# Four w2 slabs in a ring, two Gram banks, decode steps moved, and a split last tile in a post-LN block

## The diff under test

The w2 high and low parts keep four slabs instead of eight, so the first matrix of two blocks (b = 3 and 4) has its band in two pieces, and each of their 24 matmuls becomes two. The room that comes free holds x of groups 1 and 2, whose loads wait for nothing; only group 3 waits for the staging buffers. Gram products alternate between two banks. Of the decode steps, 19 instead of 14 stand in the early stage, 16 instead of 21 in the mix of groups 1 to 3, 37 instead of 40 in the first sweep and 32 instead of 29 in the second. Three turns move, that of block 6 into the second sweep. The last tile's second half is made as two quarters in two banks, its row statistics by bn_stats and bn_aggr on VectorE instead of sums and a square pass, and it is normalised and stored by halves.

```diff
-    EARLY_STEPS = {3: 1, 4: 2, 5: 2, 6: 2, 7: 2, 8: 2, 9: 3}
-    UNIT_STEPS = [0 if n % 8 == 2 else 1 for n in range(KB * (GROUPS - 1))]
-    FIRST_STEPS = [3 - n % 2 for n in range(TILES)]
-    SECOND_STEPS = [2 if n % 5 < 4 else 1 for n in range(TILES)]
+    EARLY_STEPS = {2: 1, 3: 2, 4: 3, 5: 3, 6: 3, 7: 3, 8: 2, 9: 2}
+    UNIT_STEPS = [1 if n % 3 else 0 for n in range(KB * (GROUPS - 1))]
+    FIRST_STEPS = [3 if n % 3 == 2 else 2 for n in range(TILES)]
+    SECOND_STEPS = [3] * 5 + [2] * 8 + [1, 0, 0]
-    TURN_IN_MIX = {(1, 6): 0, (3, 4): 1}
-    TURN_IN_FIRST = {4: 2, 9: 3, 15: 4}
-    TURN_IN_SECOND = {5: 5}
+    TURN_IN_MIX = {(3, 3): 1, (1, 1): 0}
+    TURN_IN_FIRST = {4: 2, 10: 3, 15: 4}
+    TURN_IN_SECOND = {4: 5, 10: 6}
-        w1_stage = at("w1_stage", 16, [2, KB, P], f32)
-        w2_stage = at("w2_stage", 24, [2, KB, P], f32)
-        w2_lo = at("w2_lo", 32, [KB, KB, P], f32r)
-        w2_hi = at("w2_hi", 64, [KB, KB, P], f32r)
+        w1_stage = at("w1_stage", 48, [2, KB, P], f32)
+        w2_stage = at("w2_stage", 56, [2, KB, P], f32)
+        w2_lo = at("w2_lo", 80, [SLABS, KB, P], f32r)
+        w2_hi = at("w2_hi", 64, [SLABS, KB, P], f32r)
...
-            sp.wait_ge(w1_lo_made, KB)
-            sp.wait_ge(w2_lo_made, KB)
-            for r in range(PAIRS):
-                load_x(1, r)
-            sp.wait_ge(mix_made, KB)
-            for g in range(2, GROUPS):
+            for g in range(1, GROUPS):
+                if g == GROUPS - 1:
+                    sp.wait_ge(w1_lo_made, KB)
+                    sp.wait_ge(w2_lo_made, KB)
                 for r in range(PAIRS):
                     load_x(g, r)
...
+                wrap = min(end, (first // SLABS + 1) * SLABS)
+                runs = [(first, wrap)] + ([(wrap, end)] if wrap < end else [])
...
-                    nc.tensor.matmul(bank, hi, w2_hi[:, first:end, d, :], start=d == 0, stop=False)
-                    nc.tensor.matmul(bank, hi, w2_lo[:, first:end, d, :], start=False, stop=False)
-                    last = nc.tensor.matmul(bank, lo, w2_hi[:, first:end, d, :], start=False, stop=d == KB - 1)
+                    for n, (w1_part, w2_part) in enumerate(((hi, w2_hi), (hi, w2_lo), (lo, w2_hi))):
+                        for a, e in runs:
...
-                if j:
-                    pe.wait_ge(squares_read, j)
+                if j >= 2:
+                    pe.wait_ge(squares_read, j - 1)
...
-            turn(LAST_PAIR)
             for j in range(4):
...
+                elif j == LAST:
+                    pe.wait_ge(biased, 2 * (j - 4) + 2)
+                    linear_part(j, 2, 1).then_inc(last_done, 1)
+                    pe.wait_ge(biased, 2 * (j - 3) + 2)
+                    linear_part(j, 3, 1, (j + 1) % 4).then_inc(last_done, 1)
...
             def make_w2_hi(t):
                 act.wait_ge(w2_loaded[t % 2], 16 * (t // 2 + 1))
-                nc.scalar.activation(w2_hi[:, t, :, :], ...)
+                if t >= SLABS:
+                    act.wait_ge(mix_made, t - SLABS + 2)
+                nc.scalar.activation(w2_hi[:, t % SLABS, :, :], ...)
...
-            for j in range(TILES):
+            for j in range(LAST):
                 add_bias(j, 0)
                 if j:
                     normalise2(j - 1)
...
                 add_bias(j, 1)
...
-            normalise2(TILES - 1)
+            last_part(0)
+            normalise2(LAST - 1)
+            collect_flag()
+            last_part(1)
+            last_part(2)
+            dve.wait_ge(last_counted, 4)
+            nc.vector.bn_aggr(moments[:, :], counts[:, :, :].rearrange("p a b -> p (a b)")).then_inc(last_moments, 1)
...
+            normalise_last()
```

More of the change, by code:

```diff
@@ L30, in post_ln_block @@
     BAND = 3
+    SLABS = 4
     WARM_UP = 9
@@ L37, in post_ln_block @@
     LAST_PAIR = KB - 2
+    LAST = TILES - 1
     LATE = (LAST_PAIR - 2, LAST_PAIR, LAST_PAIR + 1)
@@ L95, in post_ln_block @@
         cols = at("cols", 206.125, [19, TILES], f32)
+        counts = at("counts", 207.5625, [4, 6], f32)
+        moments = at("moments", 207.6875, [2], f32)
         flag = at("flag", 207.5, [1], i32)
@@ L126, in post_ln_block @@
         eye = eye2[:, P:2 * P]
-        FIRST_BANKS, MIX_BANKS, TURN_BANK, GRAM_BANK, SUM_BANK = (2, 3, 4), (0, 1, 2, 3), 5, 4, 7
+        FIRST_BANKS, MIX_BANKS, TURN_BANK, GRAM_BANKS, SUM_BANK = (2, 3, 4), (0, 1, 2, 3), 5, (4, 7), 7
         def mix_bank(n):
@@ L160, in post_ln_block @@
         normed = sem("normed")
+        last_done, last_biased, last_counted, last_moments, last_var = (
+            sem(n) for n in ("last_done", "last_biased", "last_counted", "last_moments", "last_var"))
+        last_rstd, last_normed, last_stored = (sem(n) for n in ("last_rstd", "last_normed", "last_stored"))
         stored = [sem(f"stored{s}") for s in range(4)]
@@ L283, in _ @@
                     reload(j + 4)
+            for h in range(2):
+                half = slice(h * HALF, (h + 1) * HALF)
+                sp.wait_ge(last_normed, h + 1)
+                sp.dma_start(out[LAST * P:, half], rows[:, LAST % 4, half]).then_inc(last_stored, 16)
             sp.wait_ge(flag_made, 1)
@@ L287, in _ @@
             for s in range(4):
-                sp.wait_ge(stored[s], 16 * (TILES // 4))
+                sp.wait_ge(stored[s], 16 * (TILES // 4 - (s == LAST % 4)))
+            sp.wait_ge(last_stored, 32)
             with nc.sync.If(wanted > 0):
@@ L336, in make_mix @@
                 first, end = band_of(b)
-                n = end - first
-                bank = acc[:, b % 2, 0:n * P].rearrange("p (t c) -> p t c", c=P)
+                wrap = min(end, (first // SLABS + 1) * SLABS)
+                runs = [(first, wrap)] + ([(wrap, end)] if wrap < end else [])
                 if b >= 2:
@@ L344, in make_mix @@
                     hi, lo = w1_hi[:, b % 2, d, :], w1_lo[:, b % 2, d, :]
-                    nc.tensor.matmul(bank, hi, w2_hi[:, first:end, d, :], start=d == 0, stop=False)
-                    nc.tensor.matmul(bank, hi, w2_lo[:, first:end, d, :], start=False, stop=False)
-                    last = nc.tensor.matmul(bank, lo, w2_hi[:, first:end, d, :], start=False, stop=d == KB - 1)
+                    for n, (w1_part, w2_part) in enumerate(((hi, w2_hi), (hi, w2_lo), (lo, w2_hi))):
+                        for a, e in runs:
+                            bank = acc[:, b % 2, (a - first) * P:(e - first) * P].rearrange("p (t c) -> p t c", c=P)
+                            slot = a % SLABS
+                            last = nc.tensor.matmul(bank, w1_part, w2_part[:, slot:slot + e - a, d, :],
+                                                    start=(d, n, a) == (0, 0, first), stop=(d, n, e) == (KB - 1, 2, end))
                 last.then_inc(mix_made, 1)
@@ L394, in _, with squares @@
                         turn(TURN_IN_MIX[g, t])
-            def squares(hi, gram_of):
+            def squares(bank, hi, gram_of):
                 for k in range(KB):
-                    last = nc.tensor.matmul(acc[:, GRAM_BANK, 0:2 * P].rearrange("p (a c) -> p a c", c=P), hi(k),
+                    last = nc.tensor.matmul(acc[:, bank, 0:2 * P].rearrange("p (a c) -> p a c", c=P), hi(k),
                                             gram_of(k), start=k == 0, stop=k == KB - 1)
@@ L405, in tile_squares @@
                 pe.wait_ge(z_lo_made, PAIRS * (g + 1))
-                if j:
-                    pe.wait_ge(squares_read, j)
-                squares(lambda k: zz[:, 1, g, k, cut], lambda k: zz[:, :, g, k, cut]).then_inc(gram_done, 1)
+                if j >= 2:
+                    pe.wait_ge(squares_read, j - 1)
+                squares(GRAM_BANKS[j % 2], lambda k: zz[:, 1, g, k, cut], lambda k: zz[:, :, g, k, cut]).then_inc(gram_done, 1)
             def linear(bank, hi_of, lo_of, weights):
@@ L416, in linear, with linear_part @@
                 return last
-            def linear_part(j, first, count):
+            def linear_part(j, first, count, in_bank=None):
                 g, c = divmod(j, PER_GROUP)
@@ L423, in linear_part @@
                     end += WIDE - QUARTER
-                bank = acc[:, j % 4, at_:end]
+                bank = acc[:, j % 4 if in_bank is None else in_bank, at_:end]
                 if count == 1:
@@ L470, in _ @@
             pe.wait_ge(bad_made, 1)
-            nc.tensor.matmul(acc[0:1, GRAM_BANK, 0:1], any_bad, one_col, start=True, stop=True).then_inc(flag_counted, 1)
+            nc.tensor.matmul(acc[0:1, GRAM_BANKS[0], 0:1], any_bad, one_col, start=True, stop=True).then_inc(flag_counted, 1)
             pe.wait_ge(flag_made, 1)
@@ L499, in general_pass @@
                         pe.wait_ge(sems["z_lo"], j + (before + 1))
-                        squares(lambda k: g_zs[:, 1, k, :], lambda k: g_zs[:, :, k, :])
+                        squares(GRAM_BANKS[0], lambda k: g_zs[:, 1, k, :], lambda k: g_zs[:, :, k, :])
                         for k in range(0, KB, 2):
@@ L534, in make_w2_hi @@
```

(54 more changed lines are left out.)

## The computation

```python
# x: 4 x 512 x 1024 f32, so 2048 rows of D = 1024
attn = einsum('ds,td->st', w1, w2) * sparse_mask          # 1024 x 1024, banded mask
x = layernorm(x + gelu(einsum('bds,st->bdt', x, attn) + b2))
e = norm(x, axis=-1)
w_l = dequant_kbit(qweight, lut4, 4)                      # bit planes -> code -> look-up, 1024 x 1024
w_h = dequant_kbit(qweight, lut8, 8)
y = where(e > 64, x @ w_h.T, x @ w_l.T) + bias
out = layernorm(x + y)
```

## Baseline

| | |
|---|---|
| time, median of 3 | 359.11 us (358.76 to 360.65) |
| the profiled execution's own time | 357.67 us |
| its span in the profile | 355.9 us |
| granted clock, mean | 0.974 |
| busy | PE 311.5, DVE 229.3, ACT 205.7, POOL 79.0 us |
| a leaf of the decode on ACT (L574, 128x1024) | 1236 ns, x56 |
| a merge of the decode on DVE (L827, 128x1024) | 1355 ns (x32), 1351 ns (x24) |
| a Gram product on PE (L398, 8 matmuls, in the chain) | 0.95 us |
| eight 128x128 transposes on PE (L373, in the chain) | 0.88 us |

### One profiled run, no edit

One profiled execution on the slowest core, in us unless ns is written; L12 is line 12 of the kernel. 1 busy time (PEld: TensorE's weight loads), 2 busy tenths in 40 slices (PEclk: granted clock), 3 DMA queues, 4 the chain that ended last, 5 costly groups with the idle time before them and its releaser, 6 DMA issues.

```text
span 355.9 us, 5109 instructions
## 1 busy us (share of the span) xinstructions
PE 311.5 (88%) x1907; PEld 276.2 (78%) x1907; DVE 229.3 (64%) x417; ACT 205.7 (58%) x266; POOL 79.0 (22%) x171
## 2 busy tenths in 40 slices
PE   4898997689686869987999999999989999999970
PEld 1898896467554659977899999999989888888850
DVE  2688696788999978688688674655534443444340
ACT  5447776299995884594693857777422444221220
POOL 1000000000001003563468730010222333332320
PEclk9699999899999999999999999999999999999995
DMA  7976628910000000000010001111531777444221
GB/s 286 335 256 203 233 82 278 392 54 2 0 0 0 0 3 15 31 29 17 30 46 32 33 29 59 46 46 44 174 116 60 229 226 247 168 158 175 92 118 68
DMA packets 20256, 39.28 MB, mean 110 GB/s; under 512 B 2048, under 2 KB 9088, under 8 KB 20224
## 3 DMA queue, kind: packets, MB, share of 16 engines
q1 hardware_dynamic: 20224, 38.87, 30.9%
HBM read 26.28 MB, written 12.58 MB: 109 GB/s over the span
## 4 chain that ended last, share of the span: by engine, by line
PE 51%; ACT 18%; DVE 17%; DMA 5%; issue 5%; POOL 1%; SPq 1%; ACTq 0%; POOLq 0%; DVEq 0%
PE acc L415 14%; PE acc L413 14%; PE acc L414 14%; ACT leaf L574 8%; DVE leaf L827 3%; DMA w_stage<-in_w2b 3%; DVE x_lo L794 3%; ACT x_hi L546 2%; DVE z L801 2%; PE acc L398 2%; ACT zz L618 2%; ACT acc L555 2%; DVE zz L862 2%; DVE dest L827 1%; DVE planes L812 1%
## 5 line engine op out<-in xcount | busy, mean ns | idle before, releaser
L413 PE MATMUL acc<-lin,zz 128*128 128x256 f32 (+2 forms) x416 | 128.8, 310 | 0.0
L415 PE MATMUL acc<-lin,zz 128*128 128x256 f32 (+2 forms) x416 | 128.4, 309 | 0.0
L414 PE MATMUL acc<-lin,zz 128*128 128x256 f32 (+2 forms) x416 | 128.2, 308 | 0.0
L415 PEld LDWEIGHTS acc<-lin,zz 128*128 128x128 f32 x416 | 78.6, 189 | 4.5
L414 PEld LDWEIGHTS acc<-lin,zz 128*128 128x128 f32 x416 | 78.7, 189 | 4.3
L413 PEld LDWEIGHTS acc<-lin,zz 128*128 128x128 f32 x416 | 78.5, 189 | 4.5
L574 ACT ACTIVATE leaf<-planes,lut,flip 128x1024 f32<-128x1024 uint16 x56 | 67.6, 1236 | 0.0
L827 DVE COPY_PREDICATED leaf<-planes,leaf 128x1024 f32<-128x1024 uint16 x32 | 43.4, 1355 | 20.2 <-ACT leaf L574 19.4
L365 PE MATMUL acc<-x_hi,mix_hi 128*128 128x512 f32 x88 | 36.6, 416 | 15.8 <-DVE z L801 8.8
L688 ACT ACTIVATE junk<-rows,cols 128x1024 bf16<-128x1024 f32 x16 | 18.4, 1150 | 48.3 <-POOL cols L1161 48.3
L950 DVE TENSOR_SCALAR rows<-rows,cols 128x1024 f32<-128x1024 f32 x16 | 13.0, 814 | 41.9 <-POOL cols L1168 41.9
(11 more groups left out here) (80 smaller groups left out, 460.9 us busy)
## 6 DMA issues: line engine op xcount, KB each, us to landing
z<-in_xt SPq DMA_DIRECT2D x16, 512.0 KB, 7.1
out_rows<-rows SPq DMA_DIRECT2D x16, 512.0 KB, 2.7
w_stage<-in_w2b SPq DMA_DIRECT2D x8, 512.0 KB, 5.9
w_stage<-in_w1b SPq DMA_DIRECT2D x8, 512.0 KB, 5.4
out_rows<-parts SPq DMA_DIRECT2D x32, 128.0 KB, 1.9
rows<-out_rows SPq DMA_DIRECT2D x16, 256.0 KB, 2.8
band<-in_mask SPq DMA_DIRECT2D x6, 192.0 KB, 2.9
off_band<-in_mask SPq DMA_DIRECT2D x2, 384.0 KB, 3.5
```

The lines of the kernel that those rows point to most:

```text
L413: nc.tensor.matmul(bank, hi, w_hi, start=k == 0, stop=False)
L414: nc.tensor.matmul(bank, hi, w_lo, start=False, stop=False)
L415: last = nc.tensor.matmul(bank, lo, w_hi, start=False, stop=k == KB - 1)
```

## Expected

TensorE bounds most of the kernel but waits for VectorE in two stages; mix -4.5, first sweep -5, early stage +3, second sweep -0.5 and end -1.5 sum to -8.5 us, so 350.6 us, range 345.5 to 356.5.

## Measured

The kernel now needs 4.9% less time.

| | before | after |
|---|---|---|
| time, median (lowest to highest) | 358.94 us (358.45 to 360.65), 4 runs | 341.18 us (340.33 to 343.14), 4 runs |
| ratio after / before | | 0.9505, 95% interval 0.9451 to 0.9558 |
| the profiled execution, its span | 357.67, 355.9 us | 343.14, 341.2 us |
| busy PE, DVE, ACT | 311.5, 229.3, 205.7 us | 309.9, 230.6, 203.8 us |

The change takes 17.8 us off, and no engine does noticeably less: what went is waiting. The execution profiled after the change is the slowest of its four, and the one profiled before was faster than the four timed ones, so the two traces differ by 14.7 us of span, not by 17.8.

The account below looks back on a forecast made before the run.

Parts of the forecast that it names:

- the mix: Mix of groups 1 to 3: VectorE is full, five decode steps leave, so the stage loses 4 to 5 us.
- the first sweep: TensorE's 8.4 us wait for the Gram bank read: second bank and three steps fewer bring 5 us back.
- The early stage: Before group 1's mix: five more decode steps cost 1.5 us, added matmuls another 1.5; +3 in the sum.
- the end: From bias pass to last normalisation: half-size passes and statistics without ScalarE save 1.5 us, halved stores a little.
- The step that failed: Five decode steps moved from mix to early stage: 4 to 5 us gained, 1.5 us charged early.
- The fear of the saves: First sweep: the Gram wait only turns into a wait for saves; part of the slower case, about 361 us, chance 0.07.
- the split bands: Early stage, making of the matrices: 48 added matmuls cost 2.5 us net, of which 1.5 shows.
- The second sweep: Three more steps, front-loaded, four banks as buffer, block 6 turned earlier: net zero to 1 us gained.
- the 1.3 us wait: TensorE's wait for VectorE at a turn, which the earlier turn of block 6 removes.
- The halved stores: End of the kernel: storing the last tile by halves saves a little, without a figure of its own.

## Review

### Why the gain was twice the forecast

The forecast was 350.6 us, 8.5 us faster, with a range of 345.5 to 356.5; the time is 341.18. The direction and the two stages that gain, the mix and the first sweep, were right. The early stage was to lose and did not, the first sweep gave nearly twice what was forecast, and the end gave almost nothing.

**The main cause.** TensorE waited for VectorE, and VectorE and ScalarE for each other; the moved decode steps and the second Gram bank take most of these waits away. With the old steps and turns in the changed kernel it took 353.35 us, so the moved steps are worth 12.2 of the 17.8 us; with two Gram banks alone, the kernel before took 353.44 us instead of 359.51, so the bank is worth 6.1.

**The step that failed: what the moved decode steps are worth.** The forecast took the mix as bound by VectorE's busy time, priced the five steps that leave it at 4 to 5 us, and charged 1.5 us for them in the early stage, so some 3 us were left. With only the early stage's and the mix's steps put back (and the turns of blocks 0 and 1 with them), the changed kernel took 350.44 us, so they are worth 9.3 us net. With the old counts but the early steps placed sooner it took 345.72 us: 4.7 of the 9.3 us came from the place alone. The place matters because of a stall that the forecast did not see, in the kernel before, where group 1's mix starts. ScalarE's timeline:

```profile
62.51 0.64 ACT L555 ACTIVATE acc<-acc,b 128x512 f32<-128x512 f32 x1
63.08 1.23 ACT L574 ACTIVATE leaf<-planes,lut,flip 128x1024 f32<-128x1024 uint16 x1
71.78 1.07 ACT L579 ACTIVATE dest<-dest 128x1024 f32<-128x1024 f32 x1 [7.47 <-DVE dest L827]
...
72.84 0.64 ACT L555 ACTIVATE acc<-acc,b 128x512 f32<-128x512 f32 x1
```

and VectorE's:

```profile
64.35 1.30 DVE L827 COPY_PREDICATED leaf<-planes,leaf 128x1024 f32<-128x1024 uint16 x1 [3.66 <-ACT leaf L574]
65.53 1.21 DVE L794 TENSOR_TENSOR x_lo<-z,x_hi 128x1024 fp32r<-128x1024 f32 x1
...
70.40 1.34 DVE L827 COPY_PREDICATED dest<-planes,leaf 128x1024 f32<-128x1024 uint16 x1
```

(A leaf is a step of the decode on ScalarE, a merge one on VectorE; the gelu, L555, is ScalarE's part of a mixed tile.) VectorE's merge at 64.35 waited 3.66 us for a leaf that stood two gelus and two high parts further on in ScalarE's order, and the low part of x that TensorE needed stood behind that merge. Then ScalarE came to the row sum of block 0 (L579), which needs the block's last merge (70.40), and sat idle for 7.47 us with a gelu and two high parts of x behind it, while VectorE still had residuals and low parts ahead of that merge. Two engines that each work in order took turns waiting. The Trainium skill, in "PSUM — Partial Sum Buffer", section "Engine vs sequencer instructions", says that the queues of ScalarE, VectorE and GpSimdE are "strict FIFO"; the trace agrees, since the gelu at 72.84 starts only after the row sum. After the change ScalarE still idles 4.53 us for that row sum, but it starts at 58.30 us, with TensorE still on the last products of group 0, and ScalarE is busy for 14.4 of the 15 us from 60 to 75 instead of 7.5. The waits list showed this before the change only as 4.9 us of TensorE waiting for the low part of x.

The mix, from the first matmul of group 1 to the end of the last, took 62.5 us before, 58.7 with the old counts placed sooner, and 57.0 after the change. So the place is worth about 3.9 us of it and the five steps fewer 1.7; they also shorten TensorE's wait for the last residual behind the mix, from 2.3 to 0.9 us. That makes some 3 us, less than the 4 to 5 that were forecast for them, and that the mix as a whole lost 5.5 us, close to the forecast, is in good part luck. With the early steps placed sooner the mix also began 3.0 us later than after the change (69.1 against 66.1), so not all of the 4.5 us by which that kernel stayed slower is the price of the five steps.

**The first sweep.** Forecast: 5 us of the 8.4 us Gram wait come back, the three steps fewer included, since the saves (ScalarE's copies of partial sums out of PSUM) stand behind the same decode. Measured: the stage is 9.1 us shorter. The second bank alone in the kernel before made it 5.0 us shorter (68.8 against 73.9), and with one bank put back into the change it was 6.0 us longer (70.8 against 64.8): the 5 us are the bank's. What the forecast left without a price is the steps. With two banks, the sweeps' own steps and turns as changed took the stage from 69.3 to 65.7 us, and the steps moved ahead of it took it to 64.8. The fear of the saves was unfounded: matmuls fill 63.80 of 64.79 us.

**The early stage.** Forecast: 3 us lost, half of it by the split bands. The matrices do end 3.7 us later (57.6 against 53.8), and they end as late without split bands: with eight slabs in the change they ended at 58.7 us, and the kernel took 341.26 us. So this loss is that of the steps, and the ring has no part in it that can be seen. But the loss is more than made up before the mix begins: from the end of the matrices to group 1's mix it took 8.6 us instead of 13.1, because TensorE's wait of 3.20 us for the low part of x is gone and one of 2.08 us fell to 0.93. Group 1's mix starts 0.8 us earlier.

**The second sweep.** Forecast: 0 to 1 us gained. Between the two traces 0.7 us is lost, but in the trace after the change TensorE waited 1.56 us for VectorE at the turn of block 5. Four other traces with the same steps in this sweep (one bank, eight slabs, and the two with 14 early steps) do not have this wait, and there the sweep took 64.7 to 64.9 us against 65.6 before. So about 0.7 us was gained, as forecast, and the 1.3 us wait that the earlier turn of block 6 was to remove (at the turn of block 7, 258.93 us) is gone.

**The end.** Forecast: 1.5 us gained. The last normalisation ends 3.96 us after the last linear matmul begins (329.92 to 333.88) instead of 4.81 (344.37 to 349.18), so 0.85 us was gained there. But that matmul itself comes 0.2 us later after the mark at the start of the last sweep (75.9 against 75.7 us), in every trace with the split tile. The halved stores bring nothing: the last whole store took 3.6 us to land, where earlier whole stores take 2.6 to 2.7, and the two halves took 3.7 and 3.9. The rows of the transfers, the last one before and the halves after (KB each, median us from issue to landing):

```profile
out_rows<-rows SPq DMA_DIRECT2D x1, 512.0 KB, 3.6
```

```profile
out_rows<-rows SPq DMA_DIRECT2D x2, 256.0 KB, 3.8
```

From the mark at the start of the last sweep to the end of the span it took 87.2 us in both traces. It was 87.1 us in the other trace with the old tail and 86.5 to 86.8 in the five others with the split one, so the split tile is worth about 0.3 us in place of 1.5. The ring and the split tile together are worth 0.1 us of time (353.35 us with them and the old steps, 353.44 without), less than the runs differ.

What stays open: how the 9.3 us of the steps in the early stage and the mix divide between place and number to better than 2 or 3 us, since the four runs with the early steps placed sooner spread by 4.7 us; what the places of the turns, which were put back with the steps, have in it; and the split tail, which was not run alone and is known from the traces only.

### What to carry to other kernels

Before pricing work that is moved between two in-order engines by its busy time, look in both engines' timelines for long idle times that end on the other engine: an instruction that waits there holds up everything behind it, and here moving the steps to other places shortened the mix by more (3.9 us) than taking five out of it (1.7). A wait of TensorE for one PSUM bank to be read is cheap to remove with a second bank: of 8.4 us of such waits, 6.1 to 6.6 came back as time. A saving at the very end has to be followed to the end of the span: here 0.85 us at the last normalisation was 0.3 there.

### What the runs showed of the hardware

Splitting an fp32r matmul of 384 columns into 256 and 128 costs little. In the changed kernel the pairs follow each other every 0.23 us, the unsplit ones every 0.17 (a timeline of PE at 2.4 GHz, full clock; "x2" is two overlapping pieces):

```profile
33.03 0.40 PE L359 MATMUL acc<-w_lo,w_hi 128*128 128x128 f32 x2
33.27 0.39 PE L359 MATMUL acc<-w_hi,w_lo 128*128 128x128 f32 x2
33.49 0.39 PE L359 MATMUL acc<-w_hi 128*128 128x128 f32 x2
...
40.03 0.33 PE L359 MATMUL acc<-w_lo,w_hi 128*128 128x384 f32 x1
40.20 0.34 PE L359 MATMUL acc<-w_hi,w_lo 128*128 128x384 f32 x1
40.37 0.35 PE L359 MATMUL acc<-w_hi 128*128 128x384 f32 x1
```

That is 0.06 us for each of 48 pairs, almost 3 us of TensorE in all, and none of it shows in the time: with eight slabs, and so no pairs, the kernel took 341.26 us, against 341.18.

In the kernel before, the granted clock of the stretch from 65 to 70 us was 0.74: TensorE ran part of it at 1.2 GHz, after it had waited 3.20 us for the low part of x. The matmuls of 512 columns then started every 0.43 us, and every 0.23 us again once the clock was back:

```profile
66.89 0.47 PE L365 MATMUL acc<-x_hi,mix_hi 128*128 128x512 f32 x1 [3.20 <-DVE x_lo L794]
...
67.91 0.63 PE L365 MATMUL acc<-x_hi,mix_hi 128*128 128x512 f32 x1
68.34 0.63 PE L366 MATMUL acc<-x_lo,mix_hi 128*128 128x512 f32 x1
...
70.85 0.39 PE L366 MATMUL acc<-x_lo,mix_hi 128*128 128x512 f32 x1
71.07 0.39 PE L367 MATMUL acc<-x_hi,mix_lo 128*128 128x512 f32 x1
```

By these rows the lower clock cost some 1.4 us (an estimate: seven matmuls from 67.91 to 70.85 us, 0.2 us longer each). With the old steps in the changed kernel the clock was 1.00 from 65 to 70 us but 0.66 from 75 to 80, after a second wait for the low part of x (2.90 us). After the change, and with the early steps placed sooner, that wait is gone and the clock was 1.00 over the whole mix. So the lower clock is part of what the stall cost.
